# Products of 256 columns and turns in a row in the front, a whole first value product, and insertions in each group's copy step

## The diff under test

Front: a piece is multiplied in four products of 256 columns; its result goes to its own half of a bank and is copied by ScalarE alone, in two copies for the first weight and three for the second. VectorE turns all eight pieces with only a small copy in between. The small matrices are loaded after both large weights, and the condition is loaded from ScalarE's queue. The condition's columns are made early, and the transposes of the first gate weight move from the attention's opening into the front. Attention: in the second part of each step of groups 2 to 6 the value product is done whole after the last tile, instead of in two halves, and most insertions stand in that part.

```diff
-OPENING = [("x", 1, 0), ("x", 1, 1), ("x", 2, 0), ("x", 2, 1), ("weights", 0), ("max", 0), ("norm",)]
+OPENING = [("x", 1, 0), ("x", 1, 1), ("x", 2, 0), ("x", 2, 1), ("max", 0), ("norm",)]
...
-            (2, 0, 0): [("weights", 3)], (2, 2, 0): [("values",)], (3, 0, 0): [("weights", 4)], (3, 2, 0): [("rows", 0)],
-            (4, 0, 0): [("weights", 1)], (4, 2, 0): [("rows", 1)]}
+            (2, 0, 0): [("weights", 3), ("rows", 0)], (2, 1, 2): [("values",)], (3, 1, 2): [("weights", 1)],
+            (4, 1, 2): [("rows", 1)], (5, 1, 2): [("weights", 4)]}
...
+        def hyper_bank(w, k):
+            return (bank[k // 2], (bank[2], bank[2], bank[3], bank[5])[k])[w]
...
         @block.sync
-            sp.dma_start(cond4[:, :, :], cond.unsqueeze(1).to_broadcast([B, 4, C])).then_inc(S["ld_cond"], 16)
...
             for k in range(PIECES):
                 hyper_piece(0, k)
+            for k in range(PIECES):
+                hyper_piece(1, k)
             for n, w in enumerate((Wd, bdd, Wu, bdu)):
                 src = w if n % 2 == 0 else w.rearrange("(p q) -> p q", q=D)
                 sp.dma_start(l0_nat[:, n, :], src).then_inc(S["ld_l0"], 16)
-            for k in range(PIECES):
-                hyper_piece(1, k)
...
         @block.tensor
             def hyper_product(w, k):
...
-                turned = hyperT[:, w, QP * k:QP * (k + 1), :].rearrange("p q (h i j) -> p h j i q", h=2, j=4)
-                for h in range(2):
-                    rows_out = bank[2 * w + h].rearrange("p (i q) -> p i q", q=D)
-                    for j in range(4):
-                        last = pe.matmul(rows_out[C * j:C * (j + 1), :, QP * k:QP * (k + 1)], cond_block[:, :],
-                                         turned[:, h, j], start=True, stop=True, tile_position=(0, C * j),
-                                         skip_group_check=True)
-                if k == PIECES - 1:
-                    last.then_inc(S["hyper_mm"], 1)
+                turned = hyperT[:, w, QP * k:QP * (k + 1), :].rearrange("p q (x j) -> p j x q", j=4)
+                rows_out = hyper_bank(w, k).rearrange("p (x q) -> p x q", q=2 * QP)
+                for j in range(4):
+                    last = pe.matmul(rows_out[C * j:C * (j + 1), :, QP * (k % 2):QP * (k % 2 + 1)], cond_block[:, :],
+                                     turned[:, j], start=True, stop=True, tile_position=(0, C * j), skip_group_check=True)
+                last.then_inc(S["hyper_mm"], 1)
...
+            def first_weight():
+                pe.wait_ge(S["ld_gh"], 32)
+                pe.wait_ge(S["cols_ready"], 1)
+                for m in range(M):
+                    last = pe.transpose(bank[7][:, m * P:(m + 1) * P], gate_hidden[:, 0, m, :], ident[:, :])
+                last.then_inc(S["first_weight_tr"], 1)
...
             hyper_product(0, 3)
-            transpose_l0()
-            hyper_transpose(0)
-            for k in range(PIECES):
-                hyper_product(1, k)
+            condition_columns(0)
+            hyper_product(1, 0)
+            hyper_transpose(0)
+            hyper_product(1, 1)
+            hyper_product(1, 2)
+            transpose_l0()
+            hyper_product(1, 3)
             transpose_x(0)
             hyper_transpose(1)
...
             transpose_qkvo()
-            condition_columns(0)
+            first_weight()
             l0_down(1)
...
+                    whole = c == 1 and n < 8 * G
...
                     tile(g, c, 1)
-                    values(back // NT, back % NT, 0)
+                    if not whole:
+                        values(back // NT, back % NT, 0)
                     tile(g, c, 2)
...
                     tile(g, c, 3)
-                    values(back // NT, back % NT, 1)
+                    values(back // NT, back % NT, None if whole else 1)
...
-            beside_scores(("weights", 0))
             beside_scores(("max", 0))
...
         @block.scalar
-            hyper_out(0)
+            hyper_out(0, (0, 1))
+            hyper_out(0, (2, 3))
+            hyper_out(1, (0, 1))
             act.wait_ge(S["l0_tr"], 1)
...
-            hyper_out(1)
+            hyper_out(1, (2,))
+            hyper_out(1, (3,))
...
         @block.vector
             for k in range(PIECES):
                 turn(0, k)
-            hyper_out(0)
-            for k in range(PIECES):
-                turn(1, k)
+            turn(1, 0)
+            turn(1, 1)
+            conditioned_columns(0)
+            turn(1, 2)
+            turn(1, 3)
             l0_weights()
-            delta(0)
-            hyper_out(1)
+            delta(0, 1)
             x_plus_bias(0)
-            delta(1)
+            delta(1, 2)
+            x_plus_bias(1)
```

More of the change, by code:

```diff
@@ L171, in build @@
         xT = probs[:, 0, 0:2, :]
-        hyper_rows = probs[:, 0, 2:4, :]
+        hyper_rows = [probs[:, 0, 2:4, :].rearrange("p s (x q) -> p (s x) q", q=P),
+                      hyper[:, 0, 0:2 * L].rearrange("p (x q) -> p x q", q=P)]
         l0_nat = probs[:, 1, 0, :].rearrange("p (n q) -> p n q", q=P)
@@ L201, in build @@
             down_steps down_q_ready s_maxed m_hi m_split ring_filled ring_done q_first k_first pv_done v_staged
-            v_evac cond_tr x_tr ws_evac ws_tr crep_ready rows_mm hyper_turned hyper_mm hyper_outA hyper_outD
+            v_evac cond_tr x_tr ws_evac ws_tr crep_ready rows_mm hyper_turned hyper_mm hyper_out first_weight_tr first_weight_out
             hyper_tr l0_tr l0_sum block_ready wb_ready x_evac down_mm qkvo_tr down_relu up_mm ff_evac abs_done ff_tr
@@ L304, in _ @@
                 sp.dma_start(l0_nat[:, n, :], src).then_inc(S["ld_l0"], 16)
-            for k in range(PIECES):
-                hyper_piece(1, k)
             sp.dma_start(x_tok[:, 0], x_d[0]).then_inc(S["ld_x0"], 16)
             sp.dma_start(bd_col[:, :], bd.rearrange("(p a) -> p a", a=1)).then_inc(S["ld_bd"], 16)
+            sp.dma_start(row_in[:, 0, :], bu.rearrange("(a d) -> a d", a=1).to_broadcast([P, D])).then_inc(S["ld_bu"], 16)
             sp.dma_start(x_tok[:, 1], x_d[1]).then_inc(S["ld_x1"], 16)
-            sp.dma_start(row_in[:, 0, :], bu.rearrange("(a d) -> a d", a=1).to_broadcast([P, D])).then_inc(S["ld_bu"], 16)
             for n, w in enumerate((Wq, Wk, Wv, Wo)):
@@ L317, in _ @@
                              ).then_inc(S["ld_rows"], 16)
-            sp.wait_ge(S["hyper_mm"], 2)
+            sp.wait_ge(S["hyper_mm"], 2 * PIECES)
             for n, w in enumerate((gate_w, hidden_w)):
@@ L390, in _ @@
             fill_stacks(LAID, FILLED)
-            pool.wait_ge(S["hyper_mm"], 2)
+            pool.wait_ge(S["hyper_mm"], 2 * PIECES)
             pool.memset(Vaug[:, :, :, :, DH:DH + 1], 1.0).then_inc(S["v_ones"], 1)
@@ L539, in hyper_product, with hyper_transpose @@
                 pe.wait_ge(S["block_ready"], PB)
-                turned = hyperT[:, w, QP * k:QP * (k + 1), :].rearrange("p q (h i j) -> p h j i q", h=2, j=4)
-                for h in range(2):
-                    rows_out = bank[2 * w + h].rearrange("p (i q) -> p i q", q=D)
-                    for j in range(4):
-                        last = pe.matmul(rows_out[C * j:C * (j + 1), :, QP * k:QP * (k + 1)], cond_block[:, :],
-                                         turned[:, h, j], start=True, stop=True, tile_position=(0, C * j),
-                                         skip_group_check=True)
-                if k == PIECES - 1:
-                    last.then_inc(S["hyper_mm"], 1)
[L551 to L554, removed]
+                turned = hyperT[:, w, QP * k:QP * (k + 1), :].rearrange("p q (x j) -> p j x q", j=4)
[4 more added lines that the diff above has]
+                last.then_inc(S["hyper_mm"], 1)
+            def hyper_transpose(w, hs=range(2)):
+                for h in hs:
+                    if h == 0 or w == 0:
+                        pe.wait_ge(S["hyper_out"], (2, 5)[w])
                     for i in range(4):
-                        last = pe.transpose(bank[2 * w + h][:, i * P:(i + 1) * P], hyper_rows[:, h, i * P:(i + 1) * P],
+                        last = pe.transpose(bank[2 * w + h][:, i * P:(i + 1) * P], hyper_rows[w][:, 4 * h + i, :],
                                             ident[:, :])
-                last.then_inc(S["hyper_tr"], 1)
+                    last.then_inc(S["hyper_tr"], 1)
             def transpose_l0():
@@ L575, in l0_up @@
             def l0_up(b, half):
-                pe.wait_ge(S["wb_ready"], 2 * B)
+                pe.wait_ge(S["wb_ready"], 3 * B)
                 pe.wait_ge(S["down_relu"], 2 * b + half + 1)
+                if b == 1 and half == 1:
+                    pe.wait_ge(S["first_weight_out"], 1)
                 for t in (2 * half, 2 * half + 1):
@@ L1067, in _, with hyper_out, first_weight_out @@
         def _(act):
[L1068 to L1072, removed]
+            def hyper_out(w, ks):
+                act.wait_ge(S["hyper_mm"], PIECES * w + ks[-1] + 1)
```

(37 more changed lines are left out.)

## The program it belongs to

```python
# block 0: an adapter whose two matrices depend on the condition c (2 x 32)
dWd = ((c @ Wdd.T + bdd) * 0.1).reshape(2, 128, 128)
dWu = ((c @ Wdu.T + bdu) * 0.1).reshape(2, 128, 128)
down = relu(einsum('bld,bnd->bln', x, Wd + dWd) + bd)
x = x + einsum('bln,bdn->bld', down, Wu + dWu) + bu
# block 1: 16 heads of width 8 over 512 positions, then a gated feed-forward
h = gamma(c) * rmsnorm(x) + beta(c)
q, k, v = split(h @ Wq.T), split(h @ Wk.T), split(h @ Wv.T)
o = softmax(scale * q @ k.T) @ v
x = x + alpha(c) * (o @ Wo.T)
...
# blocks 2 and 3: a quantised gated feed-forward and a conditioned layer norm
```

## The kernel as it stood

| what | value |
|---|---|
| median of 3 runs | 200.89 us (200.84 to 201.25) |
| the profiled execution's own time | 200.87 us |
| its span in the trace | 198.9 us |
| TensorE matmul busy | 177.7 us (89%) |
| VectorE busy | 148.8 us (75%) |
| ScalarE busy | 134.8 us (68%) |
| granted TensorE clock, mean | 0.983 |
| row maximum on VectorE (L1492), mean of 64 | 1223 ns |
| turn of a piece on VectorE (L1384), mean of 8 | 1229 ns |

### Profiler output for the unedited kernel

One profiled execution on the slowest core, in us unless ns is written; L12 is line 12 of the kernel. 1 busy time (PEld: TensorE's weight loads), 2 busy tenths in 40 slices (PEclk: granted clock), 3 DMA queues, 4 the chain that ended last, 5 costly groups with the idle time before them and its releaser, 6 DMA issues.

```text
span 198.9 us, 3896 instructions
## 1 busy us (share of the span) xinstructions
PE 177.7 (89%) x1321; PEld 89.9 (45%) x1321; DVE 148.8 (75%) x274; ACT 134.8 (68%) x301; POOL 56.9 (29%) x153
## 2 busy tenths in 40 slices
PE   0699889999999998989989898999999999999940
PEld 0345756545343334443433333454456755745420
DVE  2768558987668998787888989469947733499984
ACT  2030566999778676987869888767845466688890
POOL 8997100077110110111103111107300232011662
PEclk9999999999999999999999999999999999999985
DMA  4999707795996000000000000000000000000002
GB/s 140 364 393 340 226 3 225 224 238 180 301 227 145 0 7 2 1 4 3 2 5 2 4 1 3 5 3 0 3 0 2 0 0 3 0 0 0 2 3 107
DMA packets 7822, 15.76 MB, mean 79 GB/s; under 512 B 1210, under 2 KB 3194, under 8 KB 7546
## 3 DMA queue, kind: packets, MB, share of 16 engines
q1 hardware_dynamic: 7546, 15.37, 25.8%
q0 software_dynamic: 256, 0.13, 0.3%
HBM read 10.68 MB, written 4.72 MB: 77 GB/s over the span
## 4 chain that ended last, share of the span: by engine, by line
PE 66%; DVE 22%; ACT 4%; issue 3%; DMA 2%; POOL 0%; SPq 0%; DVEq 0%; ACTq 0%; POOLq 0%
PE bank L763 12%; DVE maxes L1492 11%; PE bank L733 10%; PE bank L995 7%; PE bank L843 6%; PE bank L721 6%; PE bank L544 5%; PE bank L969 3%; DVE hyper L1497 2%; DMA hyper<-in_L_cond_Wdd 2%; PE bank L744 2%; PE bank L814 2%; PE bank L645 1%; PE bank L623 1%; PE bank L556 1%
## 5 line engine op out<-in xcount | busy, mean ns | idle before, releaser
L1492 DVE TENSOR_REDUCE maxes<-bank 128x2 f32<-128x1024 f32 x64 | 77.1, 1223 | 13.4 <-PE bank L721 13.3
L1268 ACT ACTIVATE probs<-bank 128x512 f32<-128x512 f32 x128 | 68.8, 599 | 15.7 <-PE bank L733 12.6
L733 PE MATMUL bank<-Qst,Kst 64*128 64x512 f32 x128 | 43.5, 463 | 0.0
L763 PE MATMUL bank<-probs,Vst 128*32 128x256 f32 (+1 forms) x448 | 39.2, 421 | 3.0 <-DVE hyper L1497 2.9
L721 PE MATMUL bank<-Kst,Qst 64*128 64x512 f32 x128 | 39.8, 451 | 0.9 <-DVE maxes L1492 0.7
L733 PEld LDWEIGHTS bank<-Qst,Kst 64*128 64x128 f32 x128 | 18.7, 184 | 22.6 <-ACT probs L1268 14.4
L414 POOL CAST max_split<-maxes 128x8 fp32r<-128x8 f32 x16 | 3.0, 189 | 58.2 <-DVE maxes L1492 58.2
L721 PEld LDWEIGHTS bank<-Kst,Qst 64*128 64x128 f32 x128 | 15.9, 184 | 6.5 <-DVE maxes L1492 5.4
L763 PEld LDWEIGHTS bank<-probs,Vst 128*32 128x32 f32 x448 | 9.0, 107 | 20.5 <-ACT probs L1268 12.6
L422 POOL COPY Vst<-spare 128x36 f32<-128x36 f32 x32 | 6.6, 218 | 31.8 <-PE bank L763 31.8
L995 PE MATMUL bank<-up_T,hT 128*128 128x512 f32 x32 | 14.9, 599 | 0.0
(11 more groups left out here) (204 smaller groups left out, 273.8 us busy)
## 6 DMA issues: line engine op xcount, KB each, us to landing
hyper<-in_L_cond_Wdd SPq DMA_DIRECT2D x4, 512.0 KB, 5.9
hyper<-in_L_cond_Wdu SPq DMA_DIRECT2D x4, 512.0 KB, 8.2
kept_rows<-Qst SPq DMA_DIRECT2D x8, 256.0 KB, 4.0
kept_rows<-hyper SPq DMA_DIRECT2D x8, 256.0 KB, 3.2
Qst<-kept_rows SPq DMA_DIRECT2D x2, 512.0 KB, 7.8
Kst<-kept_rows SPq DMA_DIRECT2D x2, 512.0 KB, 7.9
Qst<-kept_rows SPq DMA_DIRECT2D x2, 320.0 KB, 4.3
Kst<-kept_rows SPq DMA_DIRECT2D x2, 320.0 KB, 6.0
```

What stands on the lines that cost most here:

```text
L733: pe.matmul(ring_bank(key), Kst[at:at + SEP, pair, c * P:(c + 1) * P], Qst[at:at + SEP, pair, :], start=True, stop=True).then_inc(S["ring_ ...
L763: mm = pe.matmul(OT_BANK[VW * j:VW * (j + 1), at:end], Vst[:, c, j, :], probs[:, c % 2, j, at:end], start=c == 0 and half != 1, stop=c == ...
L1268: act.activation(probs[:, c % 2, j, :], ring_bank(("e", g, c, j)), ACT.Exp, scale=ATTN_SCALE).then_inc(S["ring_done"], 1)
L1492: dve.tensor_reduce(maxes[:, pair % 2, :, t], S_BUF[n % 2][:, :].rearrange("p (q k) -> p q k", k=L), AX_X, ALU.max).then_inc(S["s_maxed"], 1)
```

## A guess before measuring

The prediction took a chain that changes hands as bound: VectorE's turns and following products in front, TensorE in attention with VectorE's maxima just behind. 2.6 + 0.4 + 2.3 = 5.3 us less gave 195.6 us, range 193.6 to 198.4.

## Measured

The edit saved 2.4% of the run time.

The changed kernel takes 196.15 us in the median (196.03 to 196.53), the kernel before 201.02 us in the same runs: 4.9 us less, a ratio of 0.9761 (95% interval 0.9745 to 0.9777). The profiled execution of the changed kernel has a span of 194.2 us, 4.7 us shorter. Where those 4.7 us lie is best read from one instruction that every version has seven times: VectorE's copy of a finished group's output. Its first and its last occurrence cut the span into front and opening, the attention groups, and the rest.

What follows compares the result with a forecast made beforehand.

Steps and rivals of the forecast that it cites:

- 2.6 us for the front: Front: last turn 2 us earlier, plus a shorter copy after the last product and cheaper 256-column products, together 2.6 us.
- 0.4 us for the opening: Opening: one group of weight turns, 0.59 us on the chain, moves to where TensorE waits in the front; perhaps 0.4 us.
- 2.3 us for attention: Attention groups: hidden copy wait and cheaper whole value product give at most 3.9 us, counted as 2.3 us.
- VectorE's turns and the products that follow them: Front: the engine chain said to bound the kernel there, before TensorE bounds the attention groups.
- the last turn of a weight piece 2 us earlier: Front: VectorE loses its idling and copy before the second weight's turns, so its last turn comes 2 us earlier.
- The copy after it: Front: the copy after the last product, 0.70 us on the chain, shrinks to half the columns.
- 256-column products may save a few tenths: Front: products of 256 columns may save a few tenths of a us, counted within the front's 2.6 us.
- The wait of 2.9 us for the copy: Attention: TensorE's wait for finished groups' output copies, about 0.58 us in each of five groups, hidden by the late value product.
- held back about 1.6 us: Attention: only 2.3 of at most 3.9 us counted; VectorE needs about 10.4 us a group, TensorE 10.1 us plus insertions.
- One product of 512 columns against two halves, 0.2 us a group: Attention: one whole value product takes 0.99 us where two halves take 0.64 + 0.57 us, about 0.2 us per group.
- The strongest way to the other side: Late small matrices eat the front's gain; value bursts delay scores some 0.4 us in five groups: about 202 us; slower 0.06.

## Looking back

### Why the predicted total held and its terms did not

The main cause of the 4.9 us is the first value product of each attention group, taken to the end of its part of the step, with insertions (other work of TensorE, put between the score tiles) beside the copy that it used to wait for. With the front undone and only that product moved, the kernel took 198.61 us against 200.82 us, and the attention stretch, from VectorE's first copy of a finished group's output to its last, fell from 72.87 to 70.28 us; with the insertions moved as well it is 69.18 us. That is 3.69 of the 4.7 us in the profiled span. With the front and the opening changed and attention left as it was, the kernel took 199.86 us, 0.9 us less by the ratio of 0.9956 (95% interval 0.9934 to 0.9979).

- The prediction was 195.6 us with a range of 193.6 to 198.4 us; 196.15 us lies in it. It was the sum of 2.6 us for the front, 0.4 us for the opening and 2.3 us for attention. The trace gives 0.66 us for front and opening together and 3.69 us for attention, and 0.35 us after the last copy, for which the prediction had no term. Two misses cancelled: that the total held is luck. The 0.35 us were not followed up. That part takes 62.8 to 63.5 us over the versions, and the granted clock, at the full 2.4 GHz up to there, had a mean of 0.76 between 190 and 194 us before, with TensorE busy 1.8 of the 4 us, and of 0.95 over the answering stretch after (185.65 to 189.65 us), with TensorE busy 1.6 us.
- The step that failed is the front: "VectorE's turns and the products that follow them" as bound, the last turn of a weight piece 2 us earlier, hence 2.6 us. The turn did end 1.8 us earlier (16.46 instead of 18.25 us). But TensorE ended its last product at 19.81 us, when before it ended at 19.6 us. From 9.55 us on it worked without a pause: the products of six pieces, about 7.1 us by the chain of waits, transposes, 2.2 us, and the condition's columns, 0.98 us, which the change moved there from behind the products.
- What the front did gain lies behind that product. The copy after it was shortened as predicted, from 0.70 us on the chain before to 0.39 us, which are off the chain now. The condition's columns no longer stand ahead of the adapter's products for the second sequence, where they took 0.98 us of the chain; the transposes of the first gate weight, 0.44 us, stand there instead. So the product with the weights of q, k and v starts at 27.46 us instead of 27.85 us.
- The opening's 0.4 us failed with the front. These transposes were to leave the opening and stand where TensorE waits, but it did not wait there, and they are on the chain. At 27.46 us the gain was 0.39 us, at the first copy 0.66 us, so the opening's share of this one execution is under 0.3 us.
- "256-column products may save a few tenths" failed too. The products' busy time is 10.0 us after and 9.9 us before, for half as many. What costs is where the values lie: 128 bytes apart. In a kernel whose products read neighbouring values, and so multiply other columns than the reference's, two pieces took 1.07 us instead of 2.38 us. With the second weight's products alone read so, the last product ended 1.5 us sooner, which shows TensorE as the bound. The Trainium skill, SBUF — State Buffer, Specifications (TRN2), states 16-byte lines that need two hits each for the full rate. A stride of 128 bytes has one hit a line, and these rows agree with a loss of about half.
- Even that earlier product gave no time: 196.22 us. The first gate weight's transposes, which the change put into the front, then waited 2.4 us for their load.
- Attention was right in kind and undersized. The wait of 2.9 us for the copy is gone. The prediction held back about 1.6 us because VectorE's eight maxima and a copy come to 10.4 us, and because the condition's first rows move ahead of a stretch that VectorE sets. The groups take 10.9 to 11.2 us with their insertions, VectorE is busy 10.2 to 10.3 us of that, and TensorE waited for its maxima 0.8 us in the whole execution, against 0.7 us before, so VectorE held next to nothing back. The rows' move was a gain: 0.84 us of TensorE's work cost 0.35 us there.
- "One product of 512 columns against two halves, 0.2 us a group" had the right size and the wrong reason. With both halves moved to the end of the part and left as halves, the kernel took 198.55 us, against 198.61 us with the whole product there. On the chain of waits the two halves in direct succession took 1.00 us and the whole product 0.99 us. What was saved is one return from value products to score tiles and back.
- That the place of the insertions matters was not foreseen. With the value product gone from the middle of the part, four score tiles for ScalarE's ring of three accumulator banks stand together, and in the kernel with only that product moved TensorE's fourth weight load waits 0.39 us. Beside the copy an insertion costs less than its length: 0.49 us for transposes of 0.59 us, 0.81 us for products of 1.09 us, 0.56 us for rows of 0.84 us. That the ring is the cause is read from the trace; no run changed it. Moved alone, with the value product left in place, the insertions shortened the stretch by 0.45 us; together with it they add 1.10 us.
- The strongest way to the other side, small matrices that land late and a value product that holds back scores, did not come about. TensorE shows no wait for the adapter's small matrices in the changed kernel, and ScalarE waited 11.6 us in all for score tiles, against 12.6 us before. But the margin was small: in the version with the faster products for the second weight these matrices landed at 17.0 us, just as TensorE came to them.

### What to carry to other kernels

Before an engine's row of work is shortened, sum up the row of the engine behind it from its own rows: here TensorE's 10 us of products stood right behind the turns, and 1.8 us vanished there. When a wait for a copy recurs in each group, put the consumer later and the independent work beside the copy, and judge both together, since each alone showed only part of the gain. And a product's rate is to be read from its rows with its stride, not from its columns.

### What the runs showed of the hardware

- The same products of 256 columns, read 128 bytes apart, took about twice as long as with neighbouring values (2.38 and 1.07 us for two pieces; 5.04 and 2.35 us for the second weight's four pieces, where that weight alone was read so). In the slow stretch of the next point the difference was smaller: two pieces took 1.93 us with neighbouring values, 2.31 us in the changed kernel.
- In the version that read both weights in a row, TensorE's work between 10 and 17.5 us was slow by up to a factor of two: eight transposes of 128 by 128 took 1.97 us and their weight loads 223 ns each, against 1.09 us and 140 ns in the changed kernel. TensorE had been idle more before: it was busy 1.08 of the 2.5 us from 7.5 to 10 us, against 1.94 us in the changed kernel. But in the kernel before it was busy for all of these 2.5 us, and four transposes at 9.34 us took 1.04 us, against 0.61 us for those at 9.55 us in the changed kernel. The granted clock reads 1.00, the level of 2.4 GHz, in all these stretches, so the rows don't show the cause, and it stays open.
- The start of the attention varies between executions. After the load of the small condition weights TensorE went on at 9.34 us before, at 9.55 us in the changed kernel, and at 10.56 us in the version with only the value product moved, where TensorE waited 1.3 us for them; its first copy came at 63.41 us with the same front as before (62.52 us). Differences of a few tenths in the front of single executions are therefore not to be read as gains.
